# Split operands for router and routed bias, inputs over two queues, and a new order of small work in an attention and expert kernel

### What is the reference?

```python
x = x + xattn(layernorm(x), ctx)      # x (4, 256, 128); ctx (4, 1601, 128); attention width 128
#   Q = ln(x) Wq + bq, K = ctx Wk + bk, V = ctx Wv + bv
#   softmax(clip(Q K^T / sqrt(128), -100, 100)) V
x = x + ffn(layernorm(x))             # 8 experts, all computed; hidden width 256
#   scores = softmax(flat @ router_weight.T + router_bias); topk_w, topk_idx = top_k(scores, 2)
#   gate, up = split(flat @ gate_up_proj + gate_up_bias); clipped at 7
#   down = ((up + 1) * gate * sigmoid(1.702 gate)) @ down_proj + down_bias
#   out = sum over the top 2 of down * topk_w
```

### What was edited?

- x's first tile goes over SyncE's queue and the second over ScalarE's queue, ahead of the attention weights; the other six tiles go over SyncE's queue behind batch 0's transposed keys.
- VectorE makes the low parts of batch 0's first two chunks of keys, right after the normalisation, and GpSimd those of the other two; ScalarE copies the second high part ahead of the folded weights.
- The router takes high and low weights as one operand of 16 columns: two matmuls a tile and one more addition on VectorE (low by low is now in the sum as well).
- The routed down bias runs as one product over 24 rows of split parts (weights high, low, high; bias high, high, low) in place of a float32 product over 8 rows, with the splits made on VectorE.
- The order of small work in the expert steps changes: the last batch's value projection, transposes, low parts and routing, and in step 15 the up half is computed ahead of the gate half for the second piece.

```diff
@@ -102,7 +102,10 @@
         gate_bias = sb("gate_bias", [P, EXPERTS * 4])
         up_bias = sb("up_bias", [P, EXPERTS * 4])
         dn_sb = sb("dn_sb", [P, EXPERTS * 2 * DIM])
-        db_sb = sb("db_sb", [EXPERTS, DIM])
+        db_sb = sb("db_sb", [3 * EXPERTS, DIM])
+        db_hi, db_turns = sb("db_hi", [3 * EXPERTS, DIM], F32R), sb("db_turns", [3 * EXPERTS, DIM])
+        db_parts = sb("db_parts", [3 * EXPERTS, DIM], F32R)
+        lo_row, hi_sign = sb("lo_row", [3 * EXPERTS, 1]), sb("hi_sign", [3 * EXPERTS, 1])
 
         ident = sb("ident", [P, P])
         before = sb("before", [P, EXPERTS, EXPERTS])
@@ -146,8 +149,8 @@
 
         x2_hi = sb("x2_hi", [P, TILES * P], F32R)
         x2_lo = sb("x2_lo", [P, TILES * P], F32R)
-        wr_hi = sb("wr_hi", [P, EXPERTS], F32R)
-        wr_lo = sb("wr_lo", [P, EXPERTS], F32R)
+        wr_parts = sb("wr_parts", [P, 2 * EXPERTS], F32R)
+        wr_hi, wr_lo = wr_parts[:, 0:EXPERTS], wr_parts[:, EXPERTS:2 * EXPERTS]
         logit = sb("logit", [P, TILES, EXPERTS])
         lmax = sb("lmax", [P, TILES])
         ex = sb("ex", [P, TILES, EXPERTS])
@@ -159,7 +162,8 @@
         rank = sb("rank", [P, TILES, EXPERTS])
         w_route = sb("w_route", [P, TILES, EXPERTS])
         w_scaled = sb("w_scaled", [P, TILES * EXPERTS])
-        wT = sb("wT", [EXPERTS, TILES * P])
+        w_parts = sb("w_parts", [P, TILES, 3 * EXPERTS], F32R)
+        wT = sb("wT", [3 * EXPERTS, TILES * P], F32R)
 
         w_hi = [sb(f"w_hi{i}", [P, 2 * HIDDEN], F32R) for i in range(2)]
         w_lo = [sb(f"w_lo{i}", [P, 2 * HIDDEN], F32R) for i in range(2)]
@@ -247,8 +253,9 @@
                 sp.dma_start(ctx_sb[b][:, 0:KT_FULL, :], full).then_inc(ctx_in_s[b], 16)
                 sp.dma_start(ctx_sb[b][0:K_REST, KT_FULL, :], ctx_in[b, KT_FULL * P:KEYS, :]).then_inc(ctx_in_s[b], 16)
 
-            sp.dma_start(x_sb[:, 0:TPB], x_v[:, 0:TPB]).then_inc(x0_in, 16)
+            sp.dma_start(x_sb[:, 0:1], x_v[:, 0:1]).then_inc(x0_in, 16)
             first_keys_transposed()
+            sp.dma_start(x_sb[:, TPB:TILES], x_v[:, TPB:TILES]).then_inc(x1_in, 16)
             keys_transposed(1)
             keys(0)
             sp.dma_start(rows_sb[:], rows.partition_broadcast(P)).then_inc(rows_in, 16)
@@ -323,7 +330,7 @@
                 s = slice(b * TPB, (b + 1) * TPB)
                 inverse_root(rstd2[:, s], ve2[:, s], TPB, var2_ready, b + 1, rstd2_ready)
 
-            for c in range(1, NCH):
+            for c in range(2, NCH):
                 keys0_lo(c)
             rstd_and_shift(1)
             keys_lo(1, 0)
@@ -367,8 +374,8 @@
 
         @block.scalar
         def _(act):
+            act.dma_start(x_sb[:, 1:TPB], x_v[:, 1:TPB]).then_inc(x0_odd_in, 16)
             act.dma_start(att_sb[:], att_w).then_inc(att_in, 16)
-            act.dma_start(x_sb[:, TPB:TILES], x_v[:, TPB:TILES]).then_inc(x1_in, 16)
 
             act.wait_ge(pad_ready, 1)
             nc.scalar.activation(neg_max[:, 0:1], inv_sum[:, 0:1], ACT.Exp)
@@ -441,15 +448,15 @@
                 nc.scalar.activation(x2_hi[:, b * QUERIES:(b + 1) * QUERIES], M[:, 0:QUERIES], ACT.Copy).then_inc(x2_hi_ready, 1)
 
             keys0_hi(0)
+            keys0_hi(1)
             copy_fold()
-            keys0_hi(1)
             copy_xT(0)
             keys0_hi(2)
             split_g(0)
             keys0_hi(3)
             keys_hi(1, 0)
+            normalise(1)
             keys_hi(1, 1)
-            normalise(1)
             copy_xT(1)
             exponentials(0)
             copy_pT(0, 0)
@@ -491,17 +498,17 @@
             nc.scalar.activation(ex[:, 0:HALF, :], logit[:, 0:HALF, :], ACT.Exp).then_inc(exp_ready, 1)
             split_x2(last - 1)
 
-            def silus(step, k, col, ih):
-
-                act.wait_ge(gu_done, step * 4 + 2 * ih + 1)
+            def silus(step, k, col, ih, turn=1):
+
+                act.wait_ge(gu_done, step * 4 + 2 * ih + turn)
                 if not isinstance(step, int) or step >= 2:
                     act.wait_ge(act_ready, step * 2 + ih - 3)
                 nc.scalar.activation(gate[:, k % 2, ih, :], S[2 * ih][:], ACT.Silu, bias=gate_bias[:, bass.ds(col + ih, 1)],
                                      scale=ALPHA).then_inc(silu_ready, 1)
 
-            def ups(step, k, col, ih):
-
-                act.wait_ge(gu_done, step * 4 + 2 * ih + 2)
+            def ups(step, k, col, ih, turn=2):
+
+                act.wait_ge(gu_done, step * 4 + 2 * ih + turn)
                 nc.scalar.activation(up[:, k % 2, ih, :], S[2 * ih + 1][:], ACT.Relu,
                                      bias=up_bias[:, bass.ds(col + 2 + ih, 1)]).then_inc(up_ready, 1)
 
@@ -512,7 +519,7 @@
 
             def copy_wT(h):
                 act.wait_ge(wT_done, h + 1)
-                nc.scalar.activation(wT[:, h * HTOK:(h + 1) * HTOK], BIAS[h][0:EXPERTS, :], ACT.Copy).then_inc(wT_copied, 1)
+                nc.scalar.activation(wT[:, h * HTOK:(h + 1) * HTOK], BIAS[h][0:3 * EXPERTS, :], ACT.Copy).then_inc(wT_copied, 1)
 
             def scale_y(step, k, e):
 
@@ -562,8 +569,15 @@
                 if k == 0:
                     copy_wT(1)
                 s = k + 2
-                if s < 4:
+                if s == 2:
                     expert(i * 4 + s, s, (i * 2 + PAIR_STEPS[s][0]) * 4)
+                elif s == 3:
+                    col = (i * 2 + PAIR_STEPS[s][0]) * 4
+                    silus(i * 4 + s, s, col, 0)
+                    ups(i * 4 + s, s, col, 0)
+                    act.wait_ge(act_ready, (STEPS - 2) * 2)
+                    ups(i * 4 + s, s, col, 1, turn=1)
+                    silus(i * 4 + s, s, col, 1, turn=2)
 
 
         @block.vector
@@ -609,9 +623,9 @@
                 nc.vector.tensor_scalar(row_max[:, t0:t0 + n, NCH], consts, -1.0, clip_ends[:, 1:2],
                                         ALU.mult, ALU.add).then_inc(limits_ready, 1)
 
-            def first_keys_lo():
-                c0, _, w = SCORE_CHUNKS[0]
-                dve.wait_ge(keys0_hi_ready, 1)
+            def first_keys_lo(c):
+                c0, _, w = SCORE_CHUNKS[c]
+                dve.wait_ge(keys0_hi_ready, c + 1)
                 nc.vector.tensor_tensor(ct_lo[0][:, c0:c0 + w], keysT0_sb[:, c0:c0 + w], ct_hi[0][:, c0:c0 + w].bitcast(F32),
                                         ALU.subtract).then_inc(keys0_first_lo, 1)
 
@@ -690,8 +704,10 @@
                 s = slice(b * TPB, (b + 1) * TPB)
                 dve.wait_ge(r_done, b + 1)
                 dve.wait_ge(rows_in, 16)
-                nc.vector.tensor_tensor(logit[:, s, :], M[:, 0:TPB * EXPERTS].rearrange("p (t e) -> p t e", e=EXPERTS),
-                                        rb_sb.unsqueeze(1).to_broadcast([P, TPB, EXPERTS]), ALU.add).then_inc(logit_ready, 1)
+                parts = M[:, 0:TPB * 2 * EXPERTS].rearrange("p (t j e) -> p t j e", j=2, e=EXPERTS)
+                link(nc.vector.tensor_tensor(logit[:, s, :], parts[:, :, 0, :],
+                                             rb_sb.unsqueeze(1).to_broadcast([P, TPB, EXPERTS]), ALU.add))
+                nc.vector.tensor_tensor(logit[:, s, :], parts[:, :, 1, :], logit[:, s, :], ALU.add).then_inc(logit_ready, 1)
 
             def logit_maximum(b):
                 s = slice(b * TPB, (b + 1) * TPB)
@@ -765,9 +781,22 @@
                 link(nc.vector.tensor_reduce(rank[:, s, :], beats[:].rearrange("p (t e) j -> p t e j", e=EXPERTS), AX.X, ALU.add))
                 link(nc.vector.scalar_tensor_tensor(w_route[:, s, :], rank[:, s, :], float(TOP_K), prob[:, s, :],
                                                     ALU.is_lt, ALU.mult))
-
+                nc.vector.tensor_copy(w_parts[:, s, 2 * EXPERTS:3 * EXPERTS], w_route[:, s, :])
+                link(nc.vector.tensor_copy(w_parts[:, s, 0:EXPERTS], w_route[:, s, :]))
+                nc.vector.tensor_tensor(w_parts[:, s, EXPERTS:2 * EXPERTS], w_route[:, s, :],
+                                        w_parts[:, s, 0:EXPERTS].bitcast(F32), ALU.subtract).then_inc(w_parts_ready, 1)
                 nc.vector.tensor_scalar(w_scaled[:].rearrange("p (e t) -> p t e", t=TILES)[:, s, :], w_route[:, s, :],
                                         1.0 / ALPHA, None, ALU.mult).then_inc(route_ready, 1)
+
+            def split_down_bias():
+
+                dve.wait_ge(db_in, 16)
+                nc.vector.tensor_copy(db_hi[:], db_sb[:])
+                link(nc.vector.tensor_reduce(lo_row[:], ident[0:3 * EXPERTS, 2 * EXPERTS:3 * EXPERTS], AX.X, ALU.add))
+                link(nc.vector.tensor_scalar(hi_sign[:], lo_row[:], -2.0, 1.0, ALU.mult, ALU.add))
+                link(nc.vector.tensor_scalar(db_turns[:], db_hi[:].bitcast(F32), hi_sign[:], None, ALU.mult))
+                nc.vector.scalar_tensor_tensor(db_parts[:], db_sb[:], lo_row[:], db_turns[:], ALU.mult,
+                                               ALU.add).then_inc(db_parts_ready, 1)
 
             def split_w_hi(e, buf, steps=0):
 
@@ -787,12 +816,14 @@
```

(68 more changed lines are left out.)

### Where does the old version spend its time?

One profiled execution on the slowest core, in us unless ns is written; L12 is line 12 of the kernel. 1 busy time (PEld: TensorE's weight loads), 2 busy tenths in 40 slices (PEclk: granted clock), 3 DMA queues, 4 the chain that ended last, 5 costly groups with the idle time before them and its releaser, 6 DMA issues.

```text
span 153.4 us, 2991 instructions
## 1 busy us (share of the span) xinstructions
PE 147.6 (96%) x988; PEld 133.9 (87%) x988; DVE 103.3 (67%) x287; ACT 101.1 (66%) x206; POOL 52.1 (34%) x51
## 2 busy tenths in 40 slices
PE   7889899999999999999999999999999999999992
PEld 7878899999999999989888887789888888887892
DVE  0789769295959595871884999948754368552673
ACT  3576698839385554768866638957779777769440
POOL 1499269043516100300167623321233321233020
PEclk9999999999999999999999999999999999999999
DMA  4999999910000000000000000000000000000022
GB/s 126 389 312 373 388 406 394 314 47 6 0 0 0 4 0 0 4 2 0 0 0 4 0 0 0 0 4 2 0 0 0 0 0 0 0 2 4 2 68 68
DMA packets 5909, 11.21 MB, mean 73 GB/s; under 512 B 380, under 2 KB 3336, under 8 KB 5896
## 3 DMA queue, kind: packets, MB, share of 16 engines
q1 hardware_dynamic: 4968, 10.52, 19.5%
q10 hardware_dynamic: 928, 0.53, 1.2%
HBM read 10.52 MB, written 0.52 MB: 72 GB/s over the span
## 4 chain that ended last, share of the span: by engine, by line
PE 73%; DVE 16%; POOL 3%; issue 3%; DMA 2%; ACT 2%; DVEq 0%
PE T L1148 14%; PE O L1044 13%; PE S L945 10%; PE S L946 10%; PE S L947 10%; PE T L1028 6%; DVE sc L633 3%; DMA x_sb<-in_x 2%; POOL ex L311 2%; DVE xT L848 2%; POOL rstd L283 1%; DVE up L839 1%; PE S L1148 1%; DVE w_lo L781 1%; ACT pr L420 1%
## 5 line engine op out<-in xcount | busy, mean ns | idle before, releaser
L839 DVE TENSOR_SCALAR up<-up 128x512 f32<-128x512 f32 x32 | 13.9, 436 | 24.7 <-ACT up L505 24.7
L352 POOL TENSOR_TENSOR x<-x,xn 128x512 f32<-128x512 f32 x13 | 17.3, 1330 | 38.6 <-ACT xn L525 38.6
L428 ACT ACTIVATE pT<-T 128x512 f32<-128x512 f32 (+1 forms) x32 | 15.4, 512 | 18.4 <-PE T L1028 18.4
L525 ACT ACTIVATE xn<-T,w_scaled 128x128 f32<-128x128 f32 x56 | 16.0, 373 | 17.2 <-PE T L1148 14.0
L945 PE MATMUL S<-x_hi,w_hi 128*128 128x512 f32 x64 | 26.9, 421 | 0.2 <-DVE w_lo L781 0.2
L1044 PE MATMUL O<-pT,ctx_sb 128*128 128x128 f32 (+1 forms) x208 | 25.9, 276 | 0.2 <-ACT pT L428 0.2
L946 PE MATMUL S<-x_lo,w_hi 128*128 128x512 f32 x64 | 25.2, 394 | 0.0
L947 PE MATMUL S<-x_hi,w_lo 128*128 128x512 f32 x64 | 25.2, 393 | 0.0
L1044 PEld LDWEIGHTS O<-pT,ctx_sb 128*128 128x128 f32 (+1 forms) x208 | 24.6, 192 | 0.6 <-ACT pT L428 0.5
L633 DVE TENSOR_SCALAR_CACHE_REDUCE sc<-S,clip_hi 128x400 f32<-128x400 f32 (+1 forms) x32 | 18.8, 631 | 8.1 <-PE S L947 7.5
L499 ACT ACTIVATE keysT_sb<-S,gate_bias 128x512 f32<-128x512 f32 x32 | 22.6, 706 | 1.7 <-PE S L947 1.7
(11 more groups left out here) (134 smaller groups left out, 245.6 us busy)
## 6 DMA issues: line engine op xcount, KB each, us to landing
ctx_sb<-in_ctx SPq DMA_DIRECT2D x4, 768.0 KB
keysT_sb<-in_ctxT SPq DMA_DIRECT2D x3, 801.0 KB, 11.3
gu_sb<-in_gu SPq DMA_DIRECT2D x1, 2048.0 KB, 17.4
pT<-in_ctxT SPq DMA_DIRECT2D x1, 401.0 KB, 5.1
pT<-in_ctxT SPq DMA_DIRECT2D x2, 200.0 KB, 4.0
x_sb<-in_x ACTq DMA_DIRECT2D x1, 384.0 KB, 4.6
out_x<-xn SPq DMA_DIRECT2D x1, 256.0 KB, 2.3
out_x<-xn SPq DMA_DIRECT2D x2, 128.0 KB, 1.8
```

The source lines that it names most:

```text
L352: nc.gpsimd.tensor_tensor(acc, acc, y_sb[:, k % 2, :], ALU.add).then_inc(y_added, 1)
L525: ins = nc.scalar.activation(y_sb[:, k % 2, t * DIM:(t + 1) * DIM], T[k % 2][:, t * DIM:(t + 1) * DIM], ACT.Copy, scale=w_scaled[:, bass.d ...
L839: nc.vector.tensor_scalar(up[:, k % 2, ih, :], up[:, k % 2, ih, :], 2.0 * LIMIT, 1.0 - LIMIT, ALU.min, ALU.add).then_inc(up_clipped, 1)
```

### How long did it take before?

| | |
|---|---|
| time, median of 3 | 154.88 us (154.84 to 154.95) |
| profiled execution | 155.19 us, span 153.4 us |
| TensorE matmuls (PE) | 147.6 us busy, 96% |
| VectorE (DVE) | 103.3 us, 67% |
| ScalarE (ACT) | 101.1 us, 66% |
| GpSimd (POOL) | 52.1 us, 34% |
| TensorE busy from 24 to 74 us | 49.88 us of 50 |
| TensorE busy from 90 to 100 us | 9.45 us of 10 |
| VectorE busy from 90 to 100 us | 9.59 us of 10 |
| TensorE busy from 100 to 136 us | 36.00 us of 36 |
| granted TensorE clock | 1.0 throughout |

### Did it help?

New time over old: 1.0077, so slower.

The kernel became slower: 156.33 us (median of 10, 155.39 to 157.21) against 155.09 us for the kernel before in the same rounds. The ratio is 1.0077, with a 95% interval of 1.0048 to 1.0105. The prediction was 152.0 us. The profiled execution of the kernel after took 157.24 us with a span of 155.5 us, just above that spread; so its lines show where time went, and the size of each part is taken from timed kernels further down.

A forecast was written before the change was run, and what follows sets the result against it. The prediction took TensorE to bound the kernel nearly everywhere, with added VectorE work free while hidden behind it. Its terms, 1.2 + 0.9 + 0.6 + 0.3 + 0.1 - 0.2 = 2.9 us, gave 152.0 us, between 151.1 and 153.1 us.

The forecast's parts named there:

- x's transfer is shorter, so the head ends 0.6 us earlier: Head: half of x's transfer on each of two queues lands some 0.5 us earlier, low parts follow normalisation; gain 0.6 us.
- the routed bias and the router get cheaper on TensorE, 2.1 us: Packed TensorE: two routed biases give 0.6 us each, together 1.2; routers with four matmuls instead of six give 0.9 us.
- doing the ready products first recovers 0.3 us net at 93 to 99 us: Around 93 to 99 us, where VectorE limits TensorE: ready products before the routing recover 0.3 us, extra splits included.
- the value projection placed later makes the last batch's transposes wait, 0.2 us: Last batch: the later value projection may make its transposes wait, a loss of 0.2 us.
- the clip leaves the path of the last product, 0.1 us: Last step: the clip no longer stands in the path of the last product, a gain of 0.1 us.
- The stated way to end slower: First scores and steps up to 100 us wait over 3 us for VectorE: about 155.5 us; chance of slower 0.03.

### Why was the prediction wrong?

The forecast was 152.0 us, faster; the kernel took 156.33 us against 155.09 for the one before. The head of the kernel became 2.0 to 2.3 us slower, and the rest of the change gained 1.1 us, half of the 2.3 us forecast for it.

**The main cause: x's other six tiles arrive late, and VectorE waits for them in order ahead of work that TensorE needs.** The change queued them behind batch 0's transposed keys. They landed at 9.12 us. In the kernel before they went over ScalarE's queue, and VectorE started on them at 6.46 us without a wait. In both kernels VectorE's list has their moments ahead of the low part of the first queries, so in the kernel after it idled 2.56 us, that low part began at 10.73 us instead of 9.39, and TensorE stopped 1.38 us for it. Three timed kernels hold this up:

- with the transfers of before and all else changed, 154.49 us (ratio 0.9957, 0.9938 to 0.9976), 1.8 us less than the 156.33 us of the whole change, and 2.0 us less when each is taken against the kernel before in its own rounds;
- with the new transfers kept and only the moments moved behind the queries' low part, 155.01 us (ratio 0.9950, 0.9920 to 0.9980), although the tiles were no earlier in its trace, at 9.8 us;
- with the new transfers alone on the kernel before, 157.53 us (ratio 1.0087, 1.0040 to 1.0134).

The new transfers also made the time uneven, for a reason that stays open: the ten executions of each kernel that has them, whole or in part, spread over 1.8 to 3.6 us, and those of the two changed kernels with the transfers of before over 0.6 and 0.8 us.

The Trainium skill, page "DMA: Bandwidth & Descriptors", section "Queues, rings and completion order", says that each DMA engine takes turns packet by packet between the queue rows that have work. By that rule, six tiles with ScalarE's row nearly to themselves share the engines with the keys, and behind the keys on SyncE's row they wait for them. The traces agree in the direction: 384 KB took 4.6 us to land on ScalarE's queue in the kernel before, and 6.5 us on SyncE's, issued 1.4 us later, in the kernel after. But with the first two tiles still split over both queues they took 6.0 us on ScalarE's queue too.

**Step "x's transfer is shorter, so the head ends 0.6 us earlier": failed.** Its first half was right and even too small: the first two tiles landed 0.9 us earlier (moments from 3.08 us instead of 4.01). The prediction took the moments of the second group ahead of the queries' low part for something new, though they stood there before as well (6.46 and 9.39 us), and priced them as work alone, and not as a wait for a transfer that the same change had pushed back. The gain of 0.6 us was a loss; transfers and head order together cost 2.0 us by the medians (156.33 us against 154.32 us with the head of before), 2.3 us when each is taken against the kernel before in its own rounds. Nor did the earlier tiles help TensorE in this execution: x was normalised by 5.5 us, but its transposes stood behind the folded weights and the matmuls that keep TensorE busy, and began at 6.83 us against 6.57 before. With the six tiles put back on ScalarE's queue but the first two still split, the kernel took 155.47 us: there the last piece of keys came late, and ScalarE's list has it ahead of the queries' high part. In its trace the 401 KB of keys landed 6.6 us after their issue instead of 5.1, so what one transfer gained another lost.

**Step "the routed bias and the router get cheaper on TensorE, 2.1 us": the sizes were nearly right, and by the trace they arrived, but part was lost again further on.** A routed bias went from 1.09 to 0.59 us (forecast 0.46) and a router from 0.69 to 0.46 us, as forecast. Two routers (0.46 us) lie in the packed stretch of attention and the second bias (0.5 us) in the packed end. The other two routers and the first bias lie between 72 and 83 us: from the third batch's router to the gate/up product of the third expert step TensorE took 7.83 us (75.10 to 82.93) instead of 8.44 (72.81 to 81.25).

**Step "doing the ready products first recovers 0.3 us net at 93 to 99 us": failed.** TensorE waits there for one product of VectorE. VectorE's last long wait ahead of it is the one for the up half of the third expert step. VectorE's lines of the kernel before with TensorE's projection, then VectorE's of the kernel after:

```profile
83.66 0.43 DVE L839 TENSOR_SCALAR up<-up 128x512 f32<-128x512 f32 x1 [1.65 <-ACT up L505]
...
93.11 0.69 DVE L848 SCALAR_TENSOR_TENSOR act_odd<-keysT_sb,up 128x512 f32<-128x512 f32 x1
93.30 0.38 PE L1148 MATMUL T<-dn_sb,act_odd 128*128 128x128 f32 x2
```

```profile
85.34 0.43 DVE L870 TENSOR_SCALAR up<-up 128x512 f32<-128x512 f32 x1 [1.26 <-ACT up L512]
...
95.69 0.69 DVE L879 SCALAR_TENSOR_TENSOR act_odd<-keysT_sb,up 128x512 f32<-128x512 f32 x1
```

In both kernels VectorE starts on that up half 2.41 us behind the start of TensorE's gate/up product of the step (81.25 and 82.93 us). From there to the end of the awaited product VectorE took 10.14 us before (83.66 to 93.80) and 11.04 us after (85.34 to 96.38), while TensorE's own work up to the projection stayed the same, 12.05 us (81.25 to 93.30) and 12.04 us (82.93 to 94.97). So this stretch of VectorE's list grew by 0.90 us and the wait by as much, from 0.18 to 1.08 us; there was no slack to take it. What TensorE had saved ahead of that did arrive. In the kernel with the head of before, TensorE was 1.34 us ahead of the kernel before at that gate/up product (79.91 against 81.25 us) and 1.33 us at the start of the projection (91.97 against 93.30), but only 0.44 us behind the wait (93.42 against 93.86). As timed, that kernel was worth 1.1 us (154.32 against 155.37 us, ratio 0.9931, 0.9902 to 0.9960). With four comparisons of 0.42 us left out of VectorE's list as well, the wait was gone and the kernel took 152.97 us. Of the 0.90 us, the trace gives 0.40 us to the three added instructions that split the second half's routing weights (from the weights to the next clip 0.32 us before, 0.72 us after) and some 0.23 us to the product of the probabilities, which took 1.23 us instead of 0.82; the rest is spread over the new order of the list, and none of it was timed alone.

**Step "the value projection placed later makes the last batch's transposes wait, 0.2 us": by the trace more than that, and in another place; not timed alone.** From the first projection matmul of the first expert step to the routed bias TensorE took 2.58 us (79.30 to 81.88) instead of 2.09 (77.38 to 79.47). The transposes did not wait. The first eight projection matmuls took 1.34 us up to them where the next eight took 0.99, as TensorE waited 0.2 us for VectorE's product, which stands in VectorE's list behind a wait of 0.67 us (0.34 before) for the value projection.

**Step "the clip leaves the path of the last product, 0.1 us": no more than that.** The last 16 matmuls took 2.11 us instead of 2.17.

**The stated way to end slower** named the right place, later moments of x holding back the first scores, and was given a chance of 0.03. It deserved far more, since nothing in the argument checked when the six tiles would land in their new place. It named the extra work on VectorE too, which cost 0.90 us near 95 us.

### What carries over to other kernels?

When a transfer moves behind others in a queue, work out its new landing time and look up, on every engine, what stands behind the wait for it; here moving that wait one place down in VectorE's list was worth 1.0 to 1.3 per cent of the time, more than the 0.7 per cent that the rest of the change gained. Work added to an engine that is not the busiest is free only where it has slack: a small wait of 0.18 us for VectorE marked a place without any, and 0.90 us more on VectorE's list became 0.90 us more of TensorE's wait. Changes that are put together should be timed in parts, since here a gain of 1.1 us hid behind a loss of some 2.3.

### What did the runs show of the hardware?

The granted clock fell to 0.50 (1.2 GHz) from 11 to 14 us in the profiled execution of the kernel after. It fell between 10.50 and 10.75 us, within a stretch from 9.88 to 11.26 us in which TensorE had no matmul. The 400-column matmuls of the first scores then stepped in 0.33 us instead of 0.18. But with the six tiles put back on ScalarE's queue TensorE stood for 1.62 us and the clock stayed at 1.00, and the executions of the kernel after whose mean granted clock was 0.998 or more still have a median of 156.1 us, 1.0 us above the kernel before. So the fall comes on top of the loss in some executions and is not its main cause.

An addition on GpSimd holds up a product on VectorE, and two powers on GpSimd did not. Two timelines of the kernel after, GpSimd's and VectorE's:

```profile
80.99 6.22 POOL L318 TENSOR_TENSOR ex<-e_base,logit 128x16 f32<-128x16 f32 x2 [1.47 <-DVE logit L721]
87.02 1.29 POOL L359 TENSOR_TENSOR x<-x,xn 128x512 f32<-128x512 f32 x1
```

```profile
85.80 0.69 DVE L879 SCALAR_TENSOR_TENSOR xT<-keysT_sb,up 128x512 f32<-128x512 f32 x1
...
87.20 1.66 DVE L879 SCALAR_TENSOR_TENSOR xT<-keysT_sb,up 128x512 f32<-128x512 f32 x1
```

The product at 85.80 us lies beside the powers of 128x16, which took 6.22 us in all, and takes 0.69 us. The one at 87.20 us lies beside the addition over 128x512 that began at 87.02 us, and takes 1.66 us. GpSimd's spans are rough. The Trainium skill, page "SBUF — State Buffer", section "SBUF: two separate sides", says that a GpSimd operation that reads SBUF and a VectorE operation with two inputs in SBUF contend for one pair of ports, which the first to start holds for its whole instruction. The addition was due to end at 88.31 us, 1.11 us after the product began, and the product took 0.97 us more than alone, so the trace agrees to about 0.1 us for the addition. For the powers, which read SBUF too, it does not: the product beside them was not held up.
